# Layer norm after attention and after the feed-forward: statistics spread over VectorE steps, normalise on GpSimd

### What is the reference?

```python
def layer_norm(x, g, b):
    mu = jnp.mean(x, axis=-1, keepdims=True)
    var = jnp.mean((x - mu) ** 2, axis=-1, keepdims=True)
    return (x - mu) * jax.lax.rsqrt(var + 1e-05) * g + b

# L=4 layers, H=16 heads, D=128, DH=64, DF=512; x is (4, 512, 128)
for i in range(L):
    q, k, val = jnp.split(h @ W_qkv[i], 3, axis=-1)
    kr = (r @ W_r[i]).reshape(s_len, H, DH)
    AC = jnp.einsum('bqhd,bkhd->bhqk', q + u, k)
    BD = jnp.einsum('bqhd,khd->bhqk', q + v, kr)
    prob = jax.nn.softmax((AC + BD) * inv_sqrt_d, axis=-1)
    vec = jnp.einsum('bhqk,bkhd->bqhd', prob, val).reshape(b, s_len, H * DH)
    h = layer_norm(h + vec @ W_o[i], ln1_g[i], ln1_b[i])
    ff = jax.nn.relu(h @ W_ff1[i] + b_ff1[i]) @ W_ff2[i] + b_ff2[i]
    h = layer_norm(ff, ln2_g[i], ln2_b[i])
# around it: an adaptive layer norm and a signed gate, then a second adaptive
# norm and a mixture of 8 experts (top 2) with a SELU network as the gate
```

### What does the change do?

Pieces 3 and 8 of `finish` (subtract the mean, multiply by the root, four 128x128 tiles each) leave VectorE. They become pieces 4 and 5 of `affine` on GpSimd, placed in steps 14 and 30. For the first norm the sum, the statistics and the aggregates stand in steps 10, 11 and 12, where all three stood in step 10; its root moves from step 11 to 13. For the second the statistics move from step 26 to 27, the aggregates from 27 to 28, and the root from 27 to 29. The pieces for the last item, behind the loop, go to GpSimd as well.

```diff
--- before.py
+++ after.py
@@ -71,9 +71,9 @@
     step_of = {key: n for n in range(STEPS) for key in FILLS_AT[n]}
 
 
-    FINISH = {0: 10, 1: 10, 2: 10, 3: 12, 4: 23, 7: 26, 5: 26, 6: 27, 8: 28}
-    AFFINE = {0: 15, 1: 15, 2: 31, 3: 31}
-    RSTD_AT = {11: 0, 27: 1}
+    FINISH = {0: 10, 1: 11, 2: 12, 4: 23, 7: 26, 5: 27, 6: 28}
+    AFFINE = {4: 14, 0: 15, 1: 15, 5: 30, 2: 31, 3: 31}
+    RSTD_AT = {13: 0, 29: 1}
     FIRST, FIRST_ON = places([("kr", i) for i in range(L * PAIRS)] + [("c", 0), ("k", 0), ("q", 0), ("v", 0)], 0)
     BODY, BODY_ON = places([key for keys in FILLS_AT for key in keys], len(FIRST) % 2)
     END, END_ON = places([("h1", 0)] + [("f1", f) for f in range(FT)] + [("f2", 0), ("f2", 1)], 0)
@@ -510,9 +510,17 @@
                     last = nc.gpsimd.tensor_scalar(pr, pr, RC[:, n % 4, h:h + 1], 1.0, ALU.mult, ALU.mult)
                 last.then_inc(prob_ok, 1)
 
-            def affine(n, it, slot, params):
+            def affine(n, it, slot, params, roots):
 
                 y, z = Y[:, :, :], Z[:, :, :]
+                if n >= 4:
+                    part = (y, z)[n - 4]
+                    wait_alone(pool, rstd_ok, roots + (n - 3))
+                    for t in range(KT):
+                        last = nc.gpsimd.tensor_scalar(part[:, t, :], part[:, t, :], MV[:, t, 0:1], RS[:, t:t + 1],
+                                                       ALU.subtract, ALU.mult)
+                    last.then_inc((yn_ok, zn_ok)[n - 4], 1)
+                    return
                 a = LN[:, n, :].unsqueeze(1).to_broadcast([P, KT, D])
                 if n == 0:
                     wait_alone(pool, ld_o, params)
@@ -556,7 +564,7 @@
                         rstd(it * 2 + 2 + RSTD_AT[n], KT)
                     for i in AFFINE:
                         if AFFINE[i] == n:
-                            affine(i, it, slot, params)
+                            affine(i, it, slot, params, it * 2 + 1)
             probs(STEPS - 1, (ITEMS - 1) * STEPS)
 
             def row(b, i):
@@ -579,8 +587,8 @@
                 nc.gpsimd.tensor_tensor(hs[b], hs[b], row(b, 0), ALU.add).then_inc(norm_ok, 1)
 
             rstd(2 * L * B + 3, KT)
-            for i in range(2):
-                affine(i, ITEMS, B - 1, (L + 1) * (16 * LOADS_O))
+            for i in (4, 0, 1):
+                affine(i, ITEMS, B - 1, (L + 1) * (16 * LOADS_O), ITEMS * 2 + 2)
 
             pool.wait_ge(o_ok, ITEMS + 1)
             nc.gpsimd.memset(ONES, 1.0).then_inc(const_ok, 1)
@@ -602,8 +610,8 @@
             for b in range(B - 1):
                 copies(b)
             rstd(2 * L * B + 4, KT)
-            for i in range(2, 4):
-                affine(i, ITEMS, B - 1, (L + 1) * (16 * LOADS_O))
+            for i in (5, 2, 3):
+                affine(i, ITEMS, B - 1, (L + 1) * (16 * LOADS_O), ITEMS * 2 + 2)
             rstd(2 * L * B + 5, KT)
             copies(B - 1)
             for b in range(B):
@@ -860,7 +868,7 @@
             LINKS = 4
             y, z = Y[:, :, :].rearrange("p a b -> p (a b)"), Z[:, :, :].rearrange("p a b -> p (a b)")
 
-            def finish(n, it, slot, link, table, fills, norms=0):
+            def finish(n, it, slot, link, table, fills):
 
                 if n in (1, 5):
                     for t in range(KT):
@@ -875,12 +883,6 @@
                     dve.wait_ge(o_ok, it + 1)
                     v.tensor_tensor(y, OAC[:, :], H[:, bass.ts(slot, S)], ALU.add).then_inc(o_in, 1)
                     wait_alone(dve, o_in, it + 2)
-                elif n in (3, 8):
-                    wait_alone(dve, rstd_ok, it * 2 + (2 if n == 3 else 3) + norms)
-                    for t in range(KT):
-                        part = (y, z)[n == 8][:, t * D:(t + 1) * D]
-                        last = v.tensor_scalar(part, part, MV[:, t, 0:1], RS[:, t:t + 1], ALU.subtract, ALU.mult)
-                    last.then_inc((yn_ok, zn_ok)[n == 8], 1)
                 elif n in (4, 7):
                     i = n == 7
                     m, k, _ = table["f2", i]
@@ -958,7 +960,7 @@
 
             def finish_last(*pieces):
                 for n in pieces:
-                    finish(n, ITEMS, B - 1, link, END, fills_before(ITEMS), 1)
+                    finish(n, ITEMS, B - 1, link, END, fills_before(ITEMS))
 
             def take_transposed(b):
                 dve.wait_ge(tr_ok, b + 2)
@@ -975,7 +977,7 @@
             one = MOD2[:, :, D:2 * D]
             v.tensor_scalar(one, one, 1.0, None, ALU.add).then_inc(one_ok, 1)
             signed_gate(MOD2, link)
-            finish_last(0, 1, 2, 3)
+            finish_last(0, 1, 2)
             for signal, n in ((er_ok, 4), (eh_ok, 4)):
                 dve.sem_inc(signal, n)
             y = tk(YG[:, :, :].rearrange("p a b -> p (a b)"))
@@ -1048,7 +1050,6 @@
             gate_tiles(0)
             finish_last(4, 7, 5, 6)
             gate_tiles(1)
-            finish_last(8)
             for half in range(2):
                 dve.wait_ge(mv_in[1][half], (ITEMS * PAIRS // 2 + 1) * MOVED)
             dve.wait_ge(const_ok, 3)
```

### What does the profiler show before the change?

The page is one execution under the profiler, slowest core; times in us unless marked ns, Lnnn a source line. Parts: engine busy times, 40 slices in busy tenths (PEclk is TensorE's granted clock), DMA queues, the critical chain, the costliest instruction groups (busy, mean ns, idle before and its releaser), DMA issues. The chain is left out here.

```text
span 2134.7 us, 45454 instructions
## 1 busy us (share of the span) xinstructions
PE 1925.6 (90%) x12564; PEld 1191.9 (56%) x12564; DVE 1563.0 (73%) x2536; ACT 1400.8 (66%) x3319; POOL 1320.5 (62%) x1517
## 2 busy tenths in 40 slices
PE   7798989999898999999989999999999999947495
PEld 2455555655565655555555655565556565525395
DVE  5676768787777787877767787877787878756475
ACT  4575757777666776777667776767767777713185
POOL 1566656676666676766566666666666757653453
PEclk9899999999999999999999999999999999978698
DMA  8476767677767776777767776777686767761243
GB/s 313 110 184 156 188 143 186 162 192 178 194 159 185 177 183 167 181 186 173 196 149 190 167 187 163 193 174 193 163 191 162 187 167 186 193 151 39 68 125 95
DMA packets 168255, 360.57 MB, mean 169 GB/s; under 512 B 41591, under 2 KB 74462, under 8 KB 166928
## 3 DMA queue, kind: packets, MB, share of 16 engines
q1 hardware_dynamic: 165584, 358.39, 67.7%
q0 software_dynamic: 2496, 0.33, 0.1%
HBM read 70.50 MB, written 18.19 MB: 42 GB/s over the span
## 5 line engine op out<-in xcount | busy, mean ns | idle before, releaser
L689 ACT ACTIVATE PR<-SB,MIN 128x512 f32<-128x512 f32 x1024 | 695.9, 687 | 457.0 <-DVE MIN L898 454.6
L898 DVE TENSOR_REDUCE MIN<-SB 128x2 f32<-128x1024 f32 x512 | 622.3, 1215 | 349.8 <-PE SB L1232 347.0
L510 POOL TENSOR_SCALAR PR<-PR,RC 128x512 f32<-128x512 f32 x770 | 526.0, 698 | 505.2 <-DVE RC L903 504.9
L915 DVE STREAM_TRANSPOSE TR<-PR 128x1024 f32<-128x1024 f32 x514 | 629.1, 1224 | 35.0 <-DMA PT<-TR 24.1
L1245 PE MATMUL PVB<-PT,VV 128*64 128x256 f32 x4160 | 508.7, 387 | 9.6 <-DMA PT<-TR 9.5
L1245 PEld LDWEIGHTS PVB<-PT,VV 128*64 128x64 f32 x4160 | 278.8, 137 | 217.2 <-issue 105.8
L1232 PE MATMUL SB<-KH,QH 64*128 64x512 f32 x1024 | 257.8, 500 | 64.4 <-ACT PR L689 37.7
L1177 PE MATMUL PJ<-HTC,WQKV 128*128 128x512 f32 x516 | 264.1, 635 | 13.2 <-DVE F L920 12.4
L1232 PEld LDWEIGHTS SB<-KH,QH 64*128 64x128 f32 x1024 | 96.2, 184 | 303.5 <-issue 154.4
L689 ACT ACTIVATION_READ_ACCUMULATOR PR<-SB,MIN 128x1 f32 x1024 | 206.0, 201 | 0.0
L1232 PE MATMUL SB<-KH,QL 64*128 64x512 f32 x1024 | 204.2, 395 | 0.0
(11 more groups left out here) (187 smaller groups left out, 2320.0 us busy)
## 6 DMA issues: line engine op xcount, KB each, us to landing
PT<-TR SPq DMA_DIRECT2D x2064, 128.0 KB, 2.4
KK<-keys_of_positions SPq DMA_DIRECT2D x131, 256.0 KB, 2.7
keys_of_positions<-PT SPq DMA_DIRECT2D x8, 1024.0 KB, 5.5
PT<-in SPq DMA_DIRECT2D x23, 322.0 KB, 2.9
Y<-H SPq DMA_DIRECT2D x16, 256.0 KB, 2.9
WQKV<-in SPq DMA_DIRECT2D x5, 768.0 KB, 8.0
F<-expert_rows SPq DMA_DIRECT2D x23, 132.0 KB, 2.7
WQKV<-in SPq DMA_DIRECT2D x5, 576.0 KB, 5.1
```

Of the source, the lines that this page charges most:

```text
L510: last = nc.gpsimd.tensor_scalar(pr, pr, RC[:, n % 4, h:h + 1], 1.0, ALU.mult, ALU.mult)
L689: nc.scalar.activation(PR[:, n % 4, h, :], SB[n % 2][:, h * 512:h * 512 + 512], ACT.Exp, bias=MIN[:, n % 4, h:h + 1], scale=-1.0, accum_ou ...
L898: v.tensor_reduce(MIN[:, n % 4, :], SB[n % 2][:, :].rearrange("p (h s) -> p h s", h=2), AX_X, ALU.min).then_inc(min_ok, 1)
L915: v.transpose(TR[:, p % 2, :, :, q, :].rearrange("p j a r -> p a j r"), PR[:, n % 4, :, :].rearrange("p h (k j r) -> p (h k) j r", k=KT, r ...
```

### What were the times without the change?

| | |
|---|---|
| time, median of 3 (lowest to highest) | 2132.97 us (2113.2 to 2135.02) |
| profiled execution: its own time, its span | 2136.45 us, 2134.7 us |
| granted TensorE clock, mean | 0.963 |
| PE busy | 1925.6 us (90%) |
| VectorE (DVE) busy | 1563.0 us (73%) |
| ScalarE (ACT) busy | 1400.8 us (66%) |
| GpSimd (POOL) busy | 1320.5 us (62%) |

### What happened to the run time?

The kernel now needs 6.1% more time.

The changed kernel took 2261.86 us, median of 4 (2249.14 to 2265.42), against 2133.99 us (2113.2 to 2140.6) for the kernel before: ratio 1.0606, 95% interval 1.0522 to 1.069. That is 128 us slower; the forecast was 2198 us, range 2160 to 2230.

What follows compares the result with a forecast made beforehand. TensorE was taken to bound the loop, busy nearly all of it. From 2133 us, 16 items x 2 norms x 2.1 us, 67 us slower, with at most a few us behind the loop, made about 2198 us, range 2160 to 2230.

Steps and rivals of the forecast that it cites:

- the removal returns nothing: TensorE's waits inside the steps, 37.7 us laid to the exponential, vanish but give nothing, since TensorE arrives earlier at low_q.
- the same gate: Scores of the next pair, in both norms, wait for low_q, which ends last; they follow it by 0.3 to 0.5 us.
- the idle time: At each norm low_q comes some 2.1 us later and TensorE waits; 16 items x 2 norms make 67 us slower.
- 4.4 us of new work ahead of low_q: In GpSimd's queue, four normalising instructions of about 0.85 us (3.4 us) plus the root (1.0 us) delay low_q.
- 2.3 us of relief: GpSimd's multiplications start about 2.3 us earlier, since VectorE delivers its reciprocals sooner; subtracted from low_q's delay.
- the step from late low_q to time: Each norm's 2.1 us delay of low_q adds directly to the time, 67 us in all; TensorE has no later slack.

Runs made afterwards that it cites:

- VectorE's part alone: Kernel before with sum, statistics, aggregates and roots retimed as in the change, normalising kept on VectorE (steps 14, 30): 2200.48 us; with TensorE's loop written out 2137.64 us.

### Why the direction was right and the size was half of what was measured

The change moves four normalising instructions of each layer norm from VectorE to GpSimd. They stand there one step ahead of low_q, GpSimd's last piece for the next pair of heads, without which TensorE cannot make that pair's scores. The kernel went from 2134 to 2262 us, by 128; the forecast was 65 us more (2198; its own terms, 2133 and 67, add up to 2200).

**The main cause** is that TensorE's scores of steps 16 and 0, one pair of heads in each half of an item, wait for low_q, and that low_q stands behind the new piece (3.12 us) in GpSimd's program order, and behind the moved root (1.04 us). With TensorE's loop written out, so that no branch plays in, the change costs 112 us (2122 to 2234 us, 5.3 per cent over the kernel before). When only the order was changed, so that low_q ran ahead of the piece, this fell to 2136 us, 0.6 per cent over, with the same work on each engine. Two rivals fall with it: the 108 us of work added to GpSimd, and a contention with VectorE that would cost wherever the piece stands; both are still there in that run.

**Held: the removal returns nothing.** The prediction said that VectorE's relief would only bring TensorE earlier to the same gate, low_q. Without the branch TensorE's other waits in the loop did vanish, from 46.7 to 2.3 us, and its waits for low_q rose by more, from 26.8 to 137.9 us. The prediction also read rightly that low_q, and not the exponential that the profile of before named, ended last: with the loop of the kernel before written out, 29 of 31 such scores began 0.10 us after low_q's end.

**About right: the idle time.** 67 us were forecast (32 norms at 2.1 us, from 4.4 us of new work ahead of low_q less 2.3 us of relief). Without the branch TensorE's idle time rose by 58.5 us; with the loop in place by 83.2. The four instructions took 3.12 us for 3.4 forecast, the root 1.04 for 1.0. The relief of 2.3 us was not measured by itself.

**Failed: the step from late low_q to time.** The sum priced a late low_q as idle time alone and put nothing for what TensorE does behind the wait. After each wait of 4 to 6.7 us TensorE's granted clock was low for 3 to 6.5 us (0.50 and 0.57 in the stretches behind two of them). There a score matmul took 0.80 us for 0.50, and the first two matmuls of the next fill 3.4 to 3.8 us for 1.98. The kernel before had four waits of that length; behind the usual ones of 1.2 to 1.3 us, in the two items read, the matmuls took 0.50 us. Without the branch TensorE's busy time rose by 55.7 us at the same number of matmuls; with four idle-filling matmuls in each wait the time fell from 2234 to 2174 us. So the low clock costs about as much as the added idle time. The levels are 1.2 and 2.4 GHz by the granted clock of 0.50 and 1.00; the Trainium skill, "TensorE: Matmul & The Clock Gate", Part 1, states that the clock is binary, low when idle and high after sustained work, and the trace agrees. By these rows a forecast of a wait has to ask how long it is, not only how many there are.

**Missed entirely: the branch back.** In the kernel before TensorE's branch at the end of an item took 0.2 us in 11 of 15 turns; in the changed kernel it took 3.8 to 4.5 us in all of them, and its instruction queue moved 150 packets for 51. The Trainium skill, "Runtime: NRT & Kernel Launch", section "Instruction fetch mechanics", says that a taken branch whose target is outside the engine's current window of two pages forces a fetch. The packets at each slow branch fit that. The 11 fast ones do not, though the head of the loop lies nine packets back: the same branch to the same target took 0.2 us, with no packet moved in the items behind it, and here the measurement decides. Writing out TensorE's loop took the excess of the changed kernel from 6.1 to 5.3 per cent: some 15 us by the ratios, 28 by the medians, whose kernels before differ too (2134 and 2121 us). It is small because low_q is late there anyway. Where low_q was not late it cost more: with only the order changed and the loop kept the kernel was 2.5 per cent over, for 0.6 written out; with VectorE's part alone 3.5, for 0.75. Why the branch is slow in every turn stays open. TensorE's program is the same in the kernel before and in the one with VectorE's part alone, so it hangs on timing or on state that the trace does not show. Two items of the kernel before whose TensorE rows agree within 10 ns over their last 65 us ended in a fast and a slow branch.

**Left over.** Behind low_q, 0.6 per cent stays, and with VectorE's part alone 0.75. In the reordered kernel without the branch a new wait of 2.5 us stands at step 4 of each item, for a low_q that the norm's last pieces make late; it is 37 us of TensorE's 77 us of waits for scores. In both, the root comes later. A candidate for that, argued and not tested: VectorE's small addition of epsilon, 170 ns before, now meets sum_k, GpSimd's addition of 1.27 us in the second step of a pair, and took 1290 ns (median), and GpSimd's root waits behind it. The row shows it starting 0.02 us after sum_k and ending with it; the Trainium skill, "SBUF — State Buffer", "Who interferes with whom", describes such an exclusive lock between GpSimd and a VectorE instruction that uses both of its ports, with the loser blocked for the whole instruction. The trace agrees with that reading, though no row shows which ports were used.

### What carries over to other kernels?

Before work is moved to an engine that has idle time, look in its program order for the instruction that the bottleneck waits for next, and put the new work behind it: with the relief of VectorE set against them, the same 3.1 us cost nothing measurable behind low_q (0.6 per cent over, for 0.75 with the piece left on VectorE) and some 100 us ahead of it. Then look at the pair after that, since a full step delays the next such instruction. Add to a wait of TensorE of 4 to 5 us what the lower clock behind it costs, 1.8 us each here (55.7 us in 31), and check the branch at the loop's end before and after any retiming, since it can turn slow without one of that engine's instructions being changed.

### What did the runs show of the hardware that was not expected?

- Behind each of TensorE's 31 long waits (4.6 to 6.7 us; 4.0 to 5.0 us with its loop written out), the granted clock was 0.50 for some 3 to 6.5 us; in the items read it stayed at 1.00 around waits of 1.2 to 1.3 us. It fell behind shorter waits too: behind 13 of 15 waits of 2.5 us in the kernel with the reordered pieces and no branch. Four matmuls (3.7 us) in the wait kept it up.
- TensorE's taken branch took either 0.2 us or 3.5 to 4.9 us, and 9 instruction packets of 16 KB belonged to each slow one; no packet moved in an item behind a fast one. Removing 4 slow branches from the kernel before did not change its time (ratio 1.0005).
- A VectorE instruction of 170 ns took 1290 ns when it met a GpSimd instruction of 1.27 us.
